# A four-layer model on one core: key and value tiles formed by seven half-size block products in two early stages, and row sums turned by transposes in a late one

### What is the reference?

```python
x = x + _L0_attn_ref(...)
x = x + _L0_xattn_ref(_layernorm(x), ctx_4096, ...)      # linear attention; stage l0x
x = x + _L0_ffn_ref(_layernorm(x), A_w, B_w, Wq_w, keys) # routed low-rank ffn; stage l0f
x = x + _L1_attn_ref(...)                                # stage l1a
x = x + _L1_xattn_ref(_layernorm(x), ctx_4096, ...)      # stage l1x
...
def _L0_xattn_ref(x, context, Wq, Wkv, Wout, b_out, g):
    q = softmax(split_heads(Wq @ x), axis=-2) * scale
    k = softmax(split_heads(k), axis=-1)
    out = einsum('bhde,bhdn->bhen', einsum('bhdn,bhen->bhde', k, v), q)
    out = Wout @ out + b_out
    return (out - mean) * rsqrt(var + 1e-05) * g

def _L0_ffn_ref(x, A_w, B_w, Wq_w, keys):
    scores = (x @ Wq_w.T) @ keys.T               # 64 experts
    top_w = softmax(top_k(scores, 16))
    z = x @ A_w.T                                # 64 experts x 8
    return (z * gate) @ B_w.T * SCALING

def _L1_xattn_ref(hidden_q, hidden_kv, ...):     # 32 heads of 128
    k = hidden_kv @ Wk                           # 1024 x 512 by 512 x 4096
    v = hidden_kv @ Wv

def _L3_xattn_ref(latents, context, ...):
    q = rms_norm(latents @ Wq, q_norm_w)
```

### What does the change do?

The last 48 key and value units of l0x and l0f are no longer formed one by one. Four units (two slices of weights by two halves of tokens) are taken together as a 2x2 block product in which each product sums over two of the four 128-row slices. Seven such products replace eight. For this, VectorE forms four differences of token blocks once (`folds`), GpSimd forms four sums of weights for each set, and the results are joined from partial sums. l0x holds 56 products of two slices each (5 ahead, 6 within each tile, 3 after), where it held 33 units of four slices. VectorE adds five of a set's seven products into their places, one of them twice. ScalarE copies the other two, and GpSimd adds one of these copies. l0f holds 28 products (4 ahead, 3 within each tile), all copied by ScalarE and summed by GpSimd, where it held 15 units; its spins on the identity are placed anew. l1a still forms 8 units, now all keys. In l3x the four small products become four transposes into the whole bank, of which ScalarE reads every 32nd column. One load of weights is issued at the end of the first stage.

```diff
...
                         pe.wait_ge(pair_copied, pair(n, p) + 2)
                         for q in range(4):
-                            mm = pe.matmul(po2[:, 4 * q:4 * q + 4], sums[:, q * P:(q + 1) * P], m.ident[:, 0:P:32], start=True, stop=True)
+                            mm = pe.transpose(po2[:, q * P:(q + 1) * P], sums[:, q * P:(q + 1) * P], m.ident[:, :])
                         mm.then_inc(pair_turned, 1)
...
                         nc.scalar.activation(rq[:, p, :, :].rearrange("p h (j q) -> p h j q", j=2),
-                                             po2[:, 0:2 * T].rearrange("p (q h j) -> p h j q", h=2, j=2),
+                                             po2[:, 0:512:32].rearrange("p (q h j) -> p h j q", h=2, j=2),
...
-HELD, HELD_X, HELD_F = UNITS - 7 * 2 * GH, UNITS - T - FILL + 1, UNITS - T
+HELD, LEFT = UNITS - 7 * 2 * GH, UNITS - FILL
...
+                sp.dma_start(m.kvT[:, :, 1, GH * DH:2 * GH * DH], w_values[HELD // FILL + 1]).then_inc(wv_loaded, 16)
                 for i in range(STAGED):
                     sp.wait_ge(stored[i], 16 * HELD // STAGED + 1)
                 sp.wait_ge(rest_loaded, 64)
-                sp.wait_ge(wv_loaded, 16 * (HELD // FILL + 1))
+                sp.wait_ge(wv_loaded, 16 * (HELD // FILL + 2))
...
-        fill = Fill(nc, st, m, w_fill_keys, w_fill_values, HELD_X, HELD_F, 2)
+        seven = Seven(nc, st, m, KC, (1, 2, 3, 4, 5, 6, 7))
+        outs = st.sb("outs", [P, 7, 512])
+        ws = st.sb("ws", [P, 2, 4, 2, DH])
+        banks = [st.ps(f"seven{i}", [P, 512]) for i in range(2)]
+        wk7_loaded, summed = st.dma_sem("wk7_loaded"), st.sem("seven_summed")
+        FIRST = HELD // FILL + 1
+        STORED = (1, 3, 5, 6)
+        JOINS = {1: (), 2: ((1, 0),), 3: ((2, 0),), 4: ((0, 2, 3),), 5: ((4, 2), (3, 4)), 6: ((5, 0),), 7: ((6, 4),)}
...
         def filled(n):
 
-            return range(HELD_X + 2 * (n + 1), min(HELD_X + 2 * (n + 2), HELD_F))
+            return range(4 + 3 * n, 7 + 3 * n) if n >= 0 else range(4)
...
+                def weight_sums(q, parts):
+
+                    def half(second, k):
+                        col = (q // 2) * GH * DH + (2 * (q % 2) + second) * DH
+                        return m.kvT[:, 2 * k:2 * k + 2, 1, col:col + DH]
+
+                    low, high, low2, high2 = half(0, 0), half(0, 1), half(1, 0), half(1, 1)
+                    w = ws[:, q % 2]
+                    for i in parts:
+                        if i == 0 and q >= 2:
+                            pool.wait_ge(seven.ready, seven.at(q - 2, 6) + 2)
+                        if i in (1, 3):
+                            pool.wait_ge(seven.mixed, 4 * q + (2 if i == 1 else 3))
+                        dst, a, b, op = {0: (w[:, 0], low2, high2, ALU.add), 1: (w[:, 1], w[:, 0], low, ALU.subtract),
+                                         2: (w[:, 2], low, low2, ALU.subtract), 3: (w[:, 3], high, w[:, 1], ALU.subtract)}[i]
+                        nc.gpsimd.tensor_tensor(dst, a, b, op).then_inc(seven.mixed, 1)
+
+                def joins(steps):
+
+                    for e in steps:
+                        q, k = e // 7, e % 7 + 1
+                        for i, (dst, *src) in enumerate(JOINS[k]):
+                            x, y = src if len(src) == 2 else (dst, src[0])
+                            if i == 0:
+                                pool.wait_ge(seven.read, e + 2)
+                            pool.wait_ge(summed, 7 * q + {2: 0, 3: 1, 4: 2, 5: 3, 6: 5, 7: 6}[k] + i + 1)
+                            nc.gpsimd.tensor_tensor(outs[:, dst, :], outs[:, x, :], outs[:, y, :], ALU.add).then_inc(summed, 1)
+
+                weight_sums(0, (0, 1))
                 f.roots(pool)
-                f.residual(pool, ahead)
+                weight_sums(0, (2, 3))
+                joins(filled(-1))
+                weight_sums(1, range(4))
+                for n in range(T):
+                    joins(filled(n))
+                    if n in (1, 3):
+                        weight_sums(2 + n // 2, range(4))
+                    if n == T - 1:
+                        ahead.root(pool, n - 1, n - 1)
...
+                def step(e):
+
+                    q, k = e // 7, e % 7 + 1
+                    bank = banks[(q + k) % 2]
+                    if e >= 2:
+                        pe.wait_ge(seven.read, e)
+                    if k in seven.SUM:
+                        pe.wait_ge(seven.mixed, 4 * q + seven.SUM[k] + 2)
+                    for c in range(2):
+                        weights = ws[:, q % 2, seven.SUM[k], c, :] if k in seven.SUM else head(q, k == 7, c if k == 1 else 2 + c)
+                        mm = pe.matmul(bank[:, :], weights, seven.tokens(k, c), start=c == 0, stop=c == 1)
+                    mm.then_inc(seven.ready, 1)
+
                 def body(n, u):
                     pe.wait_ge(f.xT_ready, n + 2)
                     pe.wait_ge(zg_ready, n + 1)
@@ -2555,53 +2628,63 @@
                     if not last(n):
                         pe.wait_ge(zT_ready, n + 1)
                         f.turn(pe, n + 1)
-                        for g in filled(n)[:-1]:
-                            fill.unit(pe, g)
-                        fill.unit(pe, filled(n)[-1], 0, KC - 1)
+                    for i in filled(n)[:2]:
+                        step(i)
                     pe.wait_ge(f.xT_ready, n + 3 if not last(n) else n + 2)
-                    if n >= T - 2:
-                        pe.wait_ge(zT_ready, n + 1)
-                        spin(pe, m, f.pt, 8 if n == T - 2 else 15)
+                    pe.wait_ge(zT_ready, n + 1)
+                    spin(pe, m, f.pt, 5 if n == T - 1 else 2)
                     pe.wait_ge(zg_ready, n + 2)
                     for k in range(KC):
                         mm = pe.transpose(f.pt[:, k * P:(k + 1) * P], zg[:, k * P:(k + 1) * P], m.ident[:, :])
                     mm.then_inc(z_turned, 1)
-                    if not last(n):
-                        fill.unit(pe, filled(n)[-1], KC - 1, KC)
+                    step(filled(n)[-1])
                     pe.wait_ge(zT_ready, n + 2)
                     pe.wait_ge(f.out_copied, n + 1)
                     for k in range(KC):
                         mm = pe.matmul(f.po[:, :], zT[:, k, :], wb[:, k, :], start=k == 0, stop=k == KC - 1)
                     mm.then_inc(f.out_ready, 1)
 
-                fill.unit(pe, filled(-1)[0])
+                step(0)
+                step(1)
                 f.turn(pe, 0)
-                fill.unit(pe, filled(-1)[1])
+                step(2)
+                step(3)
                 pe.wait_ge(loaded, 64)
                 every_tile(body)
                 spin(pe, m, f.pt, 7)
...
+                def read(e):
+
+                    q, k = e // 7, e % 7 + 1
+                    act.wait_ge(seven.ready, e + 2)
+                    if q and k - 1 in STORED:
+                        act.wait_ge(seven.stored[STORED.index(k - 1)], 16 * q + 1)
+                    elif q:
+                        act.wait_ge(summed, 7 * (q - 1) + {1: 5, 3: 3, 5: 6}[k] + 2)
+                    nc.scalar.copy(outs[:, k - 1, :], banks[(q + k) % 2][:, :]).then_inc(seven.read, 1)
+
                 def body(n, u):
                     act.wait_ge(q_ready, n + 2)
                     nc.scalar.copy(qT[:, :], pq[0:ROUTER, 0:P]).then_inc(q_copied, 1)
                     if not last(n):
                         f.act(act, n + 1, 1 - u)
-                        for g in filled(n)[:-1]:
-                            fill.copy_act(act, g)
+                    for i in filled(n)[:2]:
+                        read(i)
                     act.wait_ge(top_ready, n + 2)
                     nc.scalar.activation(e[:, :], sc[:, 0, :], ACT.Exp, bias=ntop[:, :]).then_inc(e_ready, 1)
                     act.wait_ge(z_turned, n + 2)
                     nc.scalar.copy(zT[:, :, :], f.pt[:, :].rearrange("p (k t) -> p k t", k=KC)).then_inc(zT_ready, 1)
-                    if not last(n):
-                        fill.copy_act(act, filled(n)[-1])
+                    read(filled(n)[-1])
                     f.out(act, n)
...
+class Seven:
+
+
+    FOLD = {3: 1, 4: 0, 5: 2, 7: 3}
+    SUM = {3: 1, 4: 0, 5: 2, 6: 3}
+
+    def __init__(self, nc, st, m, count, order):
+        self.nc, self.m, self.count, self.order = nc, m, count, order
+        self.ready, self.read = st.sem("seven_ready"), st.sem("seven_read")
+        self.stored = [st.sem(f"seven_stored{i}") for i in range(4)]
+        self.mixed = st.sem("seven_mixed")
+
+    def at(self, q, k):
+        return 7 * q + self.order.index(k)
+
+    def tokens(self, k, c):
+        if k in self.FOLD:
+            return self.m.folds[:, self.FOLD[k], c, :]
+        return self.m.kvT[:, c if k == 1 else 2 + c, 0, 512 * (k == 6):512 * (k == 6) + 512]
+
+    def store_values(self, sp, group, half, t, buf, i):
+        dst = self.m.values1[group].rearrange("h p t d -> p h t d")[:, :, 4 * half + t, :]
```

(195 more changed lines are left out.)

142 lines of the change are left out of this document (74 added, 68 removed).

### What did one profiled run look like?

The page is one execution under the profiler, slowest core; times in us unless marked ns, Lnnn a source line. Parts: engine busy times, 40 slices in busy tenths (PEclk is TensorE's granted clock), DMA queues, the critical chain, the costliest instruction groups (busy, mean ns, idle before and its releaser), DMA issues. The chain is left out here.

```text
span 3914.9 us, 53194 instructions
## 1 busy us (share of the span) xinstructions
PE 3760.4 (96%) x20024; PEld 2165.7 (55%) x20024; DVE 2475.0 (63%) x4155; ACT 1398.3 (36%) x2547; POOL 772.8 (20%) x733
## 2 busy tenths in 40 slices
PE   8999989999998999999999999899999999999998
PEld 3444434444565677775677744555555455555564
DVE  0889976652376555558758478777677465655563
ACT  2988845552242211212123435221111233333332
POOL 1111112220002444436211211221122110000000
PEclk9999999999999999999999999999999999999999
DMA  5111121102103333202010022100100201111110
GB/s 196 56 42 41 57 85 36 41 30 81 46 15 133 130 108 119 101 24 79 1 73 1 26 103 60 53 22 22 44 22 22 72 1 38 38 38 44 40 37 25
DMA packets 133975, 215.52 MB, mean 55 GB/s; under 512 B 42576, under 2 KB 95057, under 8 KB 123105
## 3 DMA queue, kind: packets, MB, share of 16 engines
q1 hardware_dynamic: 133728, 212.19, 15.5%
HBM read 168.12 MB, written 44.04 MB: 54 GB/s over the span
## 5 line engine op out<-in xcount | busy, mean ns | idle before, releaser
L1345 PE MATMUL l3a_po<-l3a_wo,l3a_cT 128*128 128x512 f32 x512 | 229.5, 596 | 1.2 <-ACT l3a_cT L1546 1.2
L1345 PEld LDWEIGHTS l3a_po<-l3a_wo,l3a_cT 128*128 128x128 f32 x512 | 95.6, 190 | 119.9 <-issue 115.5
L851 DVE TENSOR_TENSOR x<-x,l1x_po 128x512 f32<-128x512 f32 (+1 forms) x154 | 88.4, 582 | 88.4 <-PE l1x_po L642 87.6
L1126 POOL TENSOR_TENSOR l3x_ws<-l3x_wq 128x256 f32<-128x256 f32 x16 | 14.6, 913 | 581.0 <-DMA l3x_wo<-in_L_xattn_Wo 377.8
L1229 PE MATMUL l3x_pj<-kvT,l3x_ws 128*128 128x512 f32 x256 | 120.4, 602 | 2.3 <-DVE l3x_qT L1676 2.2
L1229 PE MATMUL l3a_pj<-kvT,l3a_ws 128*128 128x512 f32 x256 | 120.5, 604 | 0.8 <-ACT l3a_saves L1488 0.8
L1345 PE MATMUL l3x_po<-l3x_wo,l3x_cT 128*128 128x512 f32 x256 | 115.3, 593 | 0.7 <-ACT l3x_cT L1546 0.7
L1345 PE MATMUL l3x_pc<-l3x_wo,l3x_cT 128*128 128x512 f32 x256 | 115.2, 593 | 0.0
L2849 POOL TENSOR_TENSOR l0x_q<-l0x_q,l0x_qi 128x512 f32<-128x512 f32 x64 | 65.4, 1044 | 229.3 <-DVE l0x_qi L3134 229.3
L2388 DVE TENSOR_SCALAR_CACHE_REDUCE l0a_keep<-l0a_keep,l0a_scalars 128x1376 uint16<-128x1376 uint16 x64 | 105.4, 1646 | 3.6 <-DVE l0a_scalars L2394 1.5
L1643 DVE TENSOR_TENSOR l3a_part<-l3a_raw,l3a_sinq 64x512 f32<-64x512 f32 x128 | 102.3, 799 | 4.0
(11 more groups left out here) (674 smaller groups left out, 8980.4 us busy)
## 6 DMA issues: line engine op xcount, KB each, us to landing
l1x_kb<-l1x_keys SPq DMA_DIRECT2D x32, 512.0 KB, 4.5
l1x_vb<-l1x_values SPq DMA_DIRECT2D x32, 512.0 KB, 3.3
l1x_keys<-l0a_kv SPq DMA_DIRECT2D x40, 256.0 KB, 2.0
fill_wk<-in_L_xattn_Wk SPq DMA_DIRECT2D x8, 1024.0 KB, 6.3
kvT<-in_L_xattn_Wv SPq DMA_DIRECT2D x8, 1024.0 KB, 5.5
l1x_values<-l0a_kv SPq DMA_DIRECT2D x32, 256.0 KB, 2.3
l1x_wq<-in_L_xattn_Wq SPq DMA_DIRECT2D x8, 1024.0 KB, 6.1
l1x_sbias<-in_L_xattn_bias SPq DMA_DIRECT2D x8, 1024.0 KB, 7.1
```

Source lines behind the costliest of these rows:

```text
L851: nc.vector.tensor_tensor(dst, dst, src, ALU.add).then_inc(added, 1)
L1345: mm = pe.matmul(outs[t % 2][:, :], cT[:, h, t * P:(t + 1) * P], wo[:, u, h, :], start=h == 0, stop=h == GH - 1)
```

### How long did it take before?

| what | value |
|---|---|
| median of 3 runs | 3918.92 us (3915.51 to 3919.32) |
| the profiled execution | 3916.77 us, its span 3914.9 us |
| TensorE busy | 3760.4 us, 96% of the span |
| VectorE, ScalarE, GpSimd busy | 63%, 36%, 20% |
| mean granted TensorE clock | 0.992 |
| l0x | from about 551 to 909 us of the span |
| l0f | from about 911 to 1051 us |

### What did the forecast say?

The prediction took TensorE's own order to set the pace in l0x and l0f. Terms of +10 (l0f), +8 (l0x tiles), -7 (l0x end) and -5 (l3x) summed to +6 us: 3925 us, range 3908 to 3940.

### What happened to the run time?

The kernel now needs 0.97% more time.

The kernel after took 3955.96 us (median of 4 runs, 3953.82 to 3958.97) against 3919.09 us for the kernel before in the same comparison: a ratio of 1.0097, 95% interval 1.0079 to 1.0114, so slower by 0.97%, some 37 us. The profiled execution took 3958.97 us, the longest of the four, with a span of 3957.0 us.

The account below looks back on a forecast made before the run.

Parts of the forecast that it names:

- the end of l0x: After l0x's last tile, the chain to the residual runs past units and a copy wait that shrink: -7 us.
- That little of the removed TensorE work reaches the end: In l0x and l0f, 24 of 192 products removed, about 20.6 us of TensorE time, little of it shortening the total.
- l0f, forecast +10 us: TensorE idles 2 us, then runs one more product before output: 5 us over six tiles, about 5 in the last two.
- That the exponential behind the copy sets the gated tile: In l0f, ScalarE's exponential waits behind a copy following about 3.5 us of products, so the gated tile comes no sooner.
- a faster end: Clearly faster, about 3908 us, if l0x reads find engines free and l0f's exponential runs earlier; over 0.2% faster: 0.19.
- The lead of l0x, forecast 0: Ahead of l0x's tiles VectorE sets the pace and the folds eat what the shorter fill gives.
- The tiles of l0x, forecast +8 us: One bank serves six short products; the last waits for a read VectorE does only after its reciprocal: +8 us.
- the late reads: In l0x's tiles, the last product waits for VectorE's read after its reciprocal: about 1.1 us in six tiles.
- The mis-sized term: In l0x's tiles, the wait where GpSimd's sum stands in between: some 3 us.
- l3x, forecast -5 us: In l3x, the turned sums' eight instructions take 0.95 us, four transposes took 0.63 us; 16 pairs give -5 us.

Follow-up runs that it names:

- everything mended: Kernel after with l0f in plain units, first weight sums of l0x ahead of GpSimd's scaling, and l0x's join done by VectorE: 3917.36 us, ratio 0.9995.

### Why was the prediction wrong?

The forecast was 3925 us with a range of 3908 to 3940 us; the change took 3956 us. The direction was slower as forecast, the size was six times too small. The main cause of the measured outcome: the seven-product form gave GpSimd, VectorE and ScalarE sums and reads that stand in the way of the chains for which TensorE waits, and behind most of the longest waits TensorE ran at its lower clock. l0f became 26.8 us longer and l0x 17.7 us longer; with l0f put back to plain units, GpSimd's weight sums moved forward and its joins in l0x given to VectorE, the kernel took 3917.4 us, a ratio of 0.9995 (0.9985 to 1.0006) to the kernel before. This kernel still has the change's gains at the end of l0x and in l3x, so not every loss is gone; the last paragraph of this section says what is left.

**That little of the removed TensorE work reaches the end: right.** Of the 24 products taken away, some 20 us, only the end of l0x gave its share: -9.9 us, forecast as -7; no run takes this part by itself. The page shows TensorE 11 us less busy in a longer span.

**l0f, forecast +10 us, measured +26.8 us: the step that failed most.** The prediction saw that the exponential stands behind ScalarE's copy, that the filler ends 2 us too soon and that a product more stands ahead of the output. What it counted came out nearly in its size: with GpSimd's joins left out, and the clock at 1.00, the stage was 8.8 us longer than in the kernel before. But it took VectorE's part of the chain at its old length and TensorE's clock as full. Neither held, and these two are the other 18.0 us. The runs divide the 26.8 us:

| l0f | us | step |
|---|---|---|
| kernel before, 15 units | 140.9 | |
| plain units, 16 of them | 144.5 (142.5 in the kernel with everything mended) | +3.6, the unit moved in from l0x |
| seven-product form, GpSimd's joins left out | 149.7 | +5.2, the form itself: TensorE waits 15.9 us in all for the gated tiles, where it waited 0.5 us |
| with the joins, idle stretch filled with spins | 157.8 | +8.1, the joins |
| the kernel after | 167.7 | +9.9, the clock |

The joins cost 8.1 us. VectorE's gate took 1.14 us instead of 0.23 us in five of the eight tiles: it read two operands from SBUF while GpSimd's join ran, and ended when the join did. In two more tiles the gate took 0.77 us and the scaling behind it 1.03 us instead of 0.25 us; in one tile, without a join beside it, the gate took 0.23 us. Gate and scaling together took 7.9 us more over the eight tiles than with the joins left out, and TensorE waited 7.9 us more. The Trainium skill, in "SBUF — State Buffer", section "Who interferes with whom", says that a VectorE instruction with two SBUF inputs contends with a GpSimd instruction that reads SBUF, and, in its section "Summary: rules for kernel authors", that the second of the two to issue is blocked until the first finishes. The trace agrees: the join started 0.2 us ahead of the gate, both ended within 0.1 us of each other, and without the joins the gate took 0.23 us.

The clock cost 9.9 us. With the joins TensorE waited 3.0 us in a tile on average, the granted clock of the stage was 0.94, and in six of the eight tiles TensorE came back at the lower of its two levels, 1.2 GHz: in one of them the first two instructions after the wait took 1.92 us. Without the joins it waited 2.1 us in seven tiles and 1.4 us in the last, the clock was 1.00, and 1.88 us were enough for four. The length of a wait did not decide by itself: in the kernel after, a tile with a wait of 2.98 us kept the full clock and one with 2.72 us lost it. With spins in the idle stretch, and the joins kept, the clock was 1.00 too. The Trainium skill, in "TensorE: Matmul & The Clock Gate", section "What's actually happening", puts it as "the default state is throttled, and activity releases the throttle"; the run with spins, which changed nothing but TensorE's activity, agrees, with a granted clock of 1.00 where it had been 0.94.

**That the exponential behind the copy sets the gated tile: right.** Put ahead of the second copy it made l0f 18.2 us shorter by itself, as the wait fell to 1.8 us and the clock rose from 0.94 to 0.99. The prediction named this as the way to a faster end, for the exponential "runs earlier", but the kernel has the order that keeps it late.

**The lead of l0x, forecast 0, measured +8.4 us: a missed wait.** The folds of VectorE were counted, GpSimd's list was not. The fourth product of the lead needs GpSimd's third weight sum (in l0x one round of four sums serves four sets), which stands in GpSimd's list behind the first part of the scaling of the first query tile, and that waits for VectorE. TensorE stood for 11.1 us and came back at the lower clock, 3.75 us for a product that takes 1.88 us. With the four sums ahead of the scaling the lead was 71.4 us, as in the kernel before, and the stage 8.3 us shorter (6.6 us against the shortest of the runs that left this stage as it was).

**The tiles of l0x, forecast +8 us, measured +19.3 us: the mechanism right, one term mis-sized.** The prediction had 1.1 us for a read late on VectorE in six tiles, and 3 us where GpSimd's sum stands between; as written the two come to 9.6 us and not to 8. Behind the late reads alone TensorE waited 1.1 us at most, 3.6 us in five places. The mis-sized term is GpSimd's sum: VectorE waited for it 13.2 us in four places, TensorE stood behind it for 5.2 us once and 2.7 us once, and the product that followed took 3.78 and 3.47 us instead of 1.88. With VectorE doing this sum itself, 10.8 us came back, where the term was 3 us. The tiles were then still 8.6 us longer than before, more than the 6.6 us that the prediction had for the reads alone.

**l3x, forecast -5 us, measured -4.8 us: right.** Four transposes take 0.60 us and eight instructions of small products took 0.95 us, 16 times.

**Which part stays open.** The 8.6 us that the tiles of l0x keep, with VectorE doing every sum, were not divided: VectorE has 56 sums in the stage where the kernel before had 33 copies, and one bank is used six times in a tile where it was used three times; no run had two banks there. The three stages sum to 39.7 us of the 42.1 us between the two spans. Of what is left, the attention of the third layer, which the change does not touch, was 3.4 us longer, and 3.4 to 4.6 us longer in all but one of the altered kernels (0.4 us with the added spins); other stages were up to 2 us shorter or longer. With everything mended this 4.0 us, the 8.6 us of the tiles and 1.6 us in l0f stand against what the end of l0x (-9.3 us) and l3x give. Why the third layer's attention is longer is not shown.

### What carries over to other kernels?

Taking filler products away saves their length only where the chain of the other engines that they cover is shorter than they are; ask first which wait ends last behind each of them. A form that saves products but adds reads and sums has to place each sum in the list of an engine that isn't waiting for something else at that point: moving one sum of each set from GpSimd to VectorE was worth 10.8 us, and moving two weight sums up in GpSimd's list 8.3 us, each read from one execution and good to some 2 us. Count the clock with every new wait of TensorE: here the clock was 9.9 of the 26.8 us lost in one stage, and spins in the idle stretch gave 9.9 us back without shortening any chain.

### What did the runs show of the hardware that was not expected?

A small VectorE instruction beside a GpSimd add of 128 by 512 took as long as the add had still to run: 1.14 us instead of 0.23 us for a gate of 128 by 64, and 1.33 us instead of 0.25 us for a scaling of one tile by a column. The clock did not follow the length of TensorE's last wait alone: waits of 2.1 us in tiles of 17.3 us left it at 1.00 throughout and one of 2.98 us did too, while a product behind a wait of 1.95 us in the lead of l0x took 3.67 us instead of 1.88. And four float32 products with only 4 columns take longer (eight instructions, 0.95 us) than four transposes of 128 columns (four instructions, 0.60 us).
